# A selective scan and a mixture of experts on one core: decays moved to SBUF, out_proj moved into the scan

## The diff under test

The decays go to a tile of SBUF, dec, instead of PSUM banks 0 to 3. In the banks that this leaves free, TensorE sums during the scan, for each of the eight token tiles, the residual and out_proj of channel blocks 0 to 2; only block 3 is left for afterwards. The layer norms read these sums from PSUM and go by pairs of token tiles; ScalarE applies the second norm. Logits and routing come ahead of the shared expert, whose down products take the tokens as output rows and need no transposes. The index step has three buffers in place of two, and matmuls that only kept TensorE warm are left out of it. The token rows are stored from SyncE's queue, and the last experts are loaded in one go.

```diff
+            dec = sbs("dec", [P, 2, TOK])
...
@@ SyncE: the rows of the tokens stored, the late experts loaded
+            rows_t = rows_d.rearrange("(t p) c -> p t c", p=P)
+            for g in range(NH):
+                ts = slice(g * TPH, (g + 1) * TPH)
+                sp.wait_ge(s_xf, TPH * (g + 1))
+                sp.dma_start(rows_t[:, ts, 0:D], xn2[:, ts, :]).then_inc(s_rows, 16)
...
-            for e in range(SECOND_E, THIRD_E):
-                load_expert(e)
-            sp.wait_ge(s_tp3, NT)
-            for e in range(THIRD_E, E):
+            for e in range(SECOND_E, E):
                 load_expert(e)
...
@@ TensorE
+            def tile_sum(t):
+                return ps[:, t // PAIR, t % PAIR * D:(t % PAIR + 1) * D]
+            def attn_part(q, t):
+                if q == 0:
+                    nc.tensor.matmul(tile_sum(t), idn[:], x1[:, t, :], start=(t % PAIR == 0), stop=False,
+                                     skip_group_check=True)
+                else:
+                    nc.tensor.matmul(tile_sum(t), sz[:, q - 1, t * P:(t + 1) * P], wout[:, q - 1, :], start=False,
+                                     stop=False, skip_group_check=True)
             pe.wait_ge(s_z, NQ)
+            pe.wait_ge(s_x1, NT)
+            pe.wait_ge(s_xdt, 1)
+            pe.wait_ge(s_wout, 32)
...
+                    if k >= 2:
+                        attn_part(q, k - 2)
+                for j in range(1, 4):
                     for k in range(4):
                         c_bcast(4 * j + k, (s_hc, 4 * j + (NS * q + k)))
                         y_add((k - 1) % 4, (s_hc, 4 * j + (NS * q + k)))
                         if k == 2:
                             y_skip(q, j)
-            def out_proj(t, blocks):
-                for q in blocks:
-                    mm = nc.tensor.matmul(ps[:, t, 0:D], sz[:, q, t * P:(t + 1) * P], wout[:, q, :],
-                                          start=(q == 0), stop=(q == NQ - 1))
-                return mm
+                        if k in (1, 3):
+                            attn_part(q, j * PAIR + k // 2)
...
+            def out_proj(t):
+                nc.tensor.matmul(tile_sum(t), sz[:, NQ - 1, t * P:(t + 1) * P], wout[:, NQ - 1, :], start=False,
+                                 stop=True, skip_group_check=True).then_inc(s_o, 1)
...
+            y_add_half(0)
+            y_add_half(1)
+            for t in range(NT):
+                pe.wait_ge(s_yz, NQ + t // TPH)
+                out_proj(t)
+            transpose_xf(0)
+            transpose_xf(1)
...
-                    keep_warm(WARM_STEP, GATE_BANK[0], idn[:], P)
+                    if t == 1:
+                        shared_down(3)
+                    if t == 4:
+                        shared_down(4)
...
+            logits(0)
+            transpose_xf(2)
+            gate_up(0)
+            transpose_xf(3)
+            logits(1)
+            transpose_scores()
+            gate_up(1)
+            gate_up(2)
+            shared_down(0)
+            gate_up(3)
+            shared_down(1)
+            ranks()
+            gate_up(4)
+            shared_down(2)
+            gate_up(5)
             slot_tokens()
             tile_experts()
-            transpose_sums(1)
+            shared_down(5)
+            pe.wait_ge(s_sg, LEAD)
             keep_warm(WARM_TILES, GATE_BANK[0], idn[:], P)
...
@@ ScalarE
-                dst = pair(slot).rearrange("p (b s) -> p b s", b=BATCH)[:, :, 1:SEQ]
+                dst = dec[:, slot, :].rearrange("p (b s) -> p b s", b=BATCH)[:, :, 1:SEQ]
...
+            def norm_x2(g):
+                act.wait_ge(s_nm, g + 1)
+                for t in range(g * PAIR, (g + 1) * PAIR):
+                    nc.scalar.activation(xn2[:, t, :], x_sb[:, t, :], ACT.Identity, scale=rstd2[:, t:t + 1],
+                                         bias=nm2[:, t:t + 1]).then_inc(s_xf, 1)
...
@@ VectorE
-                nc.vector.tensor_tensor_scan(hs[:, slot4, :], pair(slot2), dbu[:, slot4, :], 0.0,
+                nc.vector.tensor_tensor_scan(hs[:, slot4, :], dec[:, slot2, :], dbu[:, slot4, :], 0.0,
...
+            def attn_sum(g):
+                dve.wait_ge(s_o, (g + 1) * PAIR)
+                for t in pair_of(g):
+                    last = nc.vector.bn_stats(stats[:, t, :], ps[:, g, t % PAIR * D:(t % PAIR + 1) * D])
+                after(last)
+                for t in pair_of(g):
+                    last = nc.vector.bn_aggr(mv[:, t, :], stats[:, t, :])
+                last.then_inc(s_var2, 1)
 
             def make_x2(g):
-                for t in range(g * TPH, (g + 1) * TPH):
-                    last = nc.vector.tensor_tensor(x_sb[:, t, :], x_sb[:, t, :], x1[:, t, :], ALU.add)
-                return last
+                ts = slice(g * PAIR, (g + 1) * PAIR)
+                dve.wait_ge(s_sd2, g + 1)
+                after(nc.vector.reciprocal(rstd[:, ts], sd[:, ts]))
+                for t in pair_of(g):
+                    last = nc.vector.scalar_tensor_tensor(out=x_sb[:, t, :], in0=ps[:, g, t % PAIR * D:(t % PAIR + 1) * D],
+                                                          scalar=rstd[:, t:t + 1],
+                                                          in1=x_sb[:, t, :], op0=ALU.mult, op1=ALU.add)
+                after(last)
+                for t in pair_of(g):
+                    last = nc.vector.bn_stats(stats[:, t, :], x_sb[:, t, :])
+                after(last)
+                for t in pair_of(g):
+                    last = nc.vector.bn_aggr(mv2[:, t, :], stats[:, t, :])
+                last.then_inc(s_var3, 1)
...
+            attn_sum(0)
+            attn_sum(1)
+            make_x2(0)
+            make_x2(1)
+            norm2_scales(0)
+            attn_sum(2)
+            norm2_scales(1)
+            attn_sum(3)
+            make_x2(2)
             x_low(0)
-            dve.wait_ge(s_r, 1)
-            moments(lambda t: x1[:, t, :], 1, s_var2)
-            after(norm_sum(1))
-            shared_step(0, 0)
-            after(make_x2(1))
-            moments(lambda t: x_sb[:, t, :], 1, s_var3)
-            shared_step(1, 1)
-            norm_x2(1)
-            shared_step(0, 2)
             x_low(1)
+            make_x2(3)
+            norm2_scales(2)
+            norm2_scales(3)
+            nc.vector.scalar_tensor_tensor(out=nm1[:], in0=mv[:, :, 0], scalar=-1.0, in1=rstd[:], op0=ALU.mult,
+                                           op1=ALU.mult).then_inc(s_m1, 1)
+            x_low(2)
+            x_low(3)
```

More of the change, by code:

```diff
@@ L63 @@
 ROW = D + 2 * E
-EARLY_E, SECOND_E, THIRD_E = 13, 20, 28
+EARLY_E, SECOND_E = 13, 20
 GROUP_E = 4
@@ L76 @@
 ROUTER_BANK = UP_BANK[1]
-LOGIT_BANK = (ROUTER_BANK, 1)
+LOGIT_BANK = (ROUTER_BANK, GATE_BANK[1])
 IN_ORDER = (0, 1, 2, 4, 3, 5, 6, 7)
@@ L85 @@
 WARM_START, WARM_BETWEEN, WARM_IN_PROJ, WARM_SOFTPLUS, WARM_SCAN = 6, 8, 4, 5, 5
-WARM_INDEX, WARM_STEP, WARM_TILES = 8, 2, 12
+WARM_TILES = 8
+OHB = 3
+PAIR = 2
+NPAIR = NT // PAIR
 MARK, NO_SCORE = -3.0e38, 3.0e38
@@ L102 @@
 OFF_IOTA = OFF_LANE64 + 1
-NPAR = OFF_IOTA + 2
+OFF_EPS = OFF_IOTA + 2
+NPAR = OFF_EPS + 1
 def build(nc, x, w_in, params, w_out, e_bias, w_shared, w_exp, ident_d, sel_row_d, sel_c_d, sums_d, iotas_d, out):
@@ L125, in build @@
         nmr = sb("nmr", [P, NT])
+        nm1 = sb("nm1", [P, NT])
+        nm2 = sb("nm2", [P, NT])
         dv = sb("dv", [P, NT, 2])
@@ L319, in build @@
         s_wl = sem("w_low_ready")
-        s_acc = sem("sums_copied")
-        s_tp3 = sem("sums_transposed")
+        s_nm = sem("norm2_scales_ready")
+        s_m1 = sem("norm1_shift_ready")
+        s_x2 = sem("x2_shifted")
+        s_sfc = sem("biased_scores_ready")
         s_ysh = sem("shared_sums_ready")
@@ L574, in y_add_half @@
                                  skip_group_check=True).then_inc(s_y, 1)
[L576 to L590, removed]
             def transpose_xf(g):
-                for t in range(g * TPH, (g + 1) * TPH):
+                for t in range(g * PAIR, (g + 1) * PAIR):
                     pe.wait_ge(s_xf, t + 1)
                     for k in range(KD):
-                        mm = nc.tensor.transpose(ps[:, 2 * k + g, (t % TPH) * P:(t % TPH + 1) * P],
+                        mm = nc.tensor.transpose(ps[:, g, t % PAIR * D + k * P:t % PAIR * D + (k + 1) * P],
                                                  xn2[:, t, k * P:(k + 1) * P], idn[:])
                 mm.then_inc(s_tp2, 1)
+            y_add_half(0)
[5 more added lines that the diff above has]
+            transpose_xf(1)
             def from_parts(dst, high, low, cols, x_wait=None):
@@ L604, in from_parts @@
                 for n, (w, r, k) in enumerate(parts):
[L605 to L608, removed]
+                    if x_wait is not None and n == 0:
+                        pe.wait_ge(s_xh, x_wait)
+                    if x_wait is not None and r is xfl and k == 0:
+                        pe.wait_ge(s_xl, x_wait)
```

(198 more changed lines are left out.)

92 lines of the change are left out of this document (25 added, 67 removed).

## What the kernel has to compute

```python
def ssm(x):                                   # d_inner 512, 16 states
    xn = rmsnorm(x) * norm_w
    x_inner, z = split(xn @ in_proj_w.T)
    xc = silu(causal_conv4(x_inner) + conv_b)
    B, C, dt = split(xc @ x_proj_w.T);  dt = softplus(dt * dt_w + dt_b)
    h_t = exp(dt_t * A) * h_(t-1) + (dt_t * xc_t) * B_t      # for each of the 16 states
    y_t = sum_n(h_t * C_t) + D_param * xc_t
    return (y * silu(z)) @ out_proj_w.T + x
def moe(x):                                   # 32 experts of width 176, top 8, a shared expert of 352
    combine = route(x)                        # top 4 of 8 groups, then top 8, weights scaled by 2.5
    return sum_e(combine[:, e] * expert_e(x)) + shared_expert(x)
x = x + layernorm(ssm(layernorm(x)))
x = x + layernorm(moe(layernorm(x)))
```

## Where the time went without the edit

| | before |
|---|---|
| median of three runs | 624.5 us |
| profiled execution | 622.1 us, span 620.3 us |
| granted TensorE clock, mean | 0.979 |
| busy share PE / DVE / ACT / POOL | 84% / 79% / 49% / 62% |
| scan, first step's start to last product with C | 54.6 to 270.6 us |
| last product with C to the first transpose of an expert tile | 270.6 to 348.1 us |
| expert tiles | from 348.1 us |

### Its profile

One profiled execution on the slowest core, in us unless ns is written; L12 is line 12 of the kernel. 1 busy time (PEld: TensorE's weight loads), 2 busy tenths in 40 slices (PEclk: granted clock), 3 DMA queues, 4 the chain that ended last, 5 costly groups with the idle time before them and its releaser, 6 DMA issues.

```text
span 620.3 us, 9351 instructions
## 1 busy us (share of the span) xinstructions
PE 524.1 (84%) x2673; PEld 283.9 (46%) x2673; DVE 488.1 (79%) x936; ACT 302.4 (49%) x422; POOL 382.9 (62%) x278
## 2 busy tenths in 40 slices
PE   5997877677677767789899889999999999999493
PEld 5753322222223223257578634555555554555272
DVE  5979999999999999978787346767767776777364
ACT  2669433633633323321735545666666666666112
POOL 1706999799799967430210336777777776776343
PEclk9999899999999999999999989999999999999888
DMA  7027400000000000079116295333233332333293
GB/s 211 1 81 296 173 1 1 0 1 0 1 0 1 0 0 0 0 282 386 37 42 249 86 379 217 93 105 111 89 101 106 104 104 93 106 100 97 74 425 113
DMA packets 20329, 66.13 MB, mean 107 GB/s; under 512 B 5276, under 2 KB 8778, under 8 KB 18748
## 3 DMA queue, kind: packets, MB, share of 16 engines
q1 hardware_dynamic: 10508, 42.76, 18.0%
q0 software_dynamic: 7680, 21.51, 11.2%
q10 hardware_dynamic: 2096, 1.31, 0.7%
HBM read 54.75 MB, written 12.91 MB: 109 GB/s over the span
## 4 chain that ended last, share of the span: by engine, by line
PE 38%; DVE 11%; issue 7%; DMA 7%; POOL 5%; ACT 1%; SPq 1%; DVEq 0%; POOLq 0%; ACTq 0%
PE ps L758 13%; PE ps L781 11%; PE ps L771 4%; DVE hs L1336 3%; POOL dbu L1099 3%; DMA yall<-expert_rows 3%; DMA xg<-token_rows,gidx 3%; DVE hs L1330 3%; PE ps L745 3%; PE ps L609 2%; PE ps L651 2%; PE ps L567 1%; PE ps L455 1%; POOL expert_rows L1178 1%; POOL xg L1171 1%
## 5 line engine op out<-in xcount | busy, mean ns | idle before, releaser
L1099 POOL TENSOR_TENSOR dbu<-dtu,bbc 128x1024 f32<-128x1024 f32 x63 | 147.9, 2375 | 34.9 <-DVE dtu L1346 21.6
L1330 DVE TENSOR_TENSOR_SCAN hs<-ps,dbu 128x1024 f32<-128x1024 f32 x64 | 145.5, 2275 | 1.5 <-ACT ps L914 1.0
L914 ACT ACTIVATE ps<-dt,a_sb 128x1020 f32<-128x1020 f32 x64 | 71.2, 1114 | 124.4 <-DVE hs L1330 124.1
L1042 ACT COPY second<-wexp 128x1216 f32 x80 | 96.5, 1206 | 57.2 <-PE ps L781 57.1
L537 PE MATMUL ps<-hs,idn 128*128 128x512 f32 x252 | 121.8, 606 | 1.6 <-DVE sz L1340 1.6
L1178 POOL DMA_INDIRECT expert_rows<-yb,sidx x80 | 81.2, 1015 | 49.3 <-issue 30.1
L758 PE MATMUL ps<-wexp,xt 128*64 x320 | 109.0, 462 | 1.9 <-ACT xt L1028 1.2
L758 PE MATMUL ps<-second,xt 128*64 128x352 f32 x320 | 109.0, 463 | 0.0
L1171 POOL DMA_INDIRECT xg<-token_rows,gidx x80 | 78.2, 978 | 48.4 <-issue 20.7
L525 PE MATMUL ps<-c,selc 96*128 96x512 bf16 x128 | 39.1, 387 | 58.0 <-DVE hs L1336 58.0
L781 PE MATMUL ps<-wexp,hT 88*64 x320 | 86.8, 395 | 0.0
(11 more groups left out here) (213 smaller groups left out, 779.9 us busy)
## 6 DMA issues: line engine op xcount, KB each, us to landing
wexp<-w_exp SPq DMA_DIRECT2D x32, 608.0 KB, 10.3
bbc<-b_scratch SPq DMA_DIRECT2D x4, 2048.0 KB, 7.1
yall<-expert_rows SPq DMA_DIRECT2D x8, 1024.0 KB, 12.3
xg<-token_rows,gidx POOLq DMA_INDIRECT x80
expert_rows<-yb,sidx POOLq DMA_INDIRECT x80, 2.4
wraw<-w_shared SPq DMA_DIRECT2D x3, 384.0 KB, 3.5
x_sb<-x SPq DMA_DIRECT2D x2, 512.0 KB, 4.5
win<-w_in SPq DMA_DIRECT2D x2, 512.0 KB, 7.8
```

The lines of the kernel that those rows point to most:

```text
L914: nc.scalar.activation(dst, src, ACT.Exp, scale=sc).then_inc(s_da, 1)
L1042: nc.scalar.copy(second[:, j % WBUF, :], wexp[:, bass.ds(at, WE)]).then_inc(s_sec, 1)
L1099: nc.gpsimd.tensor_tensor(dbu[:, slot, :], dtu[:, q % 2, :], src, ALU.mult).then_inc(s_dbu, 1)
L1330: nc.vector.tensor_tensor_scan(hs[:, slot4, :], pair(slot2), dbu[:, slot4, :], 0.0, ALU.mult, ALU.add).then_inc(s_scan, 1)
```

## Measured

The edit cost 13.9% of the run time.

The changed kernel takes 711.73 us (median of four runs, 710.16 to 713.4); the kernel before, measured beside it, takes 625.27 us (median of four), and the ratio is 1.1388 with a 95% interval of 1.1337 to 1.1439. The profiled execution spans 710.2 us against 620.3.

| kernel | up to the first scan step | scan | scan's end to first expert tile | tiles to the end | span |
|---|---|---|---|---|---|
| before | 54.6 | 216.0 | 77.5 | 272.2 | 620.3 |
| changed | 56.1 | 306.0 | 74.7 | 273.4 | 710.2 |
| before, decays in SBUF alone | 54.1 | 305.9 | 77.5 | 275.1 | 712.6 |
| changed, dbu by memset | 53.9 | 230.5 | 74.4 | 273.7 | 632.5 |
| changed, decays in PSUM again | 55.7 | 216.0 | 82.2 | 273.3 | 627.2 |

What follows compares the result with a forecast made beforehand. VectorE set the scan's pace before; with decays in SBUF, its scan steps and GpSimd's instructions would alternate. 624.5 + 100 for the turns - 13 behind the scan gave about 712 us, range 675 to 735.

Steps and rivals of the forecast that it cites:

- The main cause: In the scan, VectorE's scan step with two SBUF inputs and GpSimd's instructions take turns, whole instructions at a time.
- The row that carried it: Just before the scan, VectorE's product of two SBUF tiles: 1.23 us with GpSimd quiet, 2.56 us inside GpSimd's first product.
- The price of the turns: Scan stretch: GpSimd's 180.38 us plus scans' 145.5 us, 326 us, say 316 with handovers, 100 us more than before.
- handovers: In the scan, changes of turn between VectorE and GpSimd overlap a little, taking 326 us to say 316.
- the products with C hide behind GpSimd's turns: In the scan, VectorE's products with C read PSUM and so run during GpSimd's turns.
- The gain behind the scan: Between scan and first expert tile, 77.50 us before: 8 to 18 us saved, 13 in the middle.
- the stretches that the forecast left as they were: The expert tiles stay as they are; the sum has no term for the time before the scan.
- The way to the other side: Scan and GpSimd share reads element by element; scan stays 216 us, time near 611; faster by over 0.5% given 0.06.

## Review

### Why the prediction was right, and where its terms were off

**The main cause: the scan step takes turns with GpSimd once both its inputs lie in SBUF.** The forecast said that moving the decays from PSUM to SBUF would make VectorE's scan step and GpSimd's products alternate instead of overlap. That held. With this move alone, made in the kernel before, the scan stretch went from 216.0 to 305.9 us and the kernel took 714.74 us against 624.03 us beside it; with the decays put back into PSUM in the changed kernel, the stretch returned to 216.0 us and the kernel took 629.62 us. With GpSimd's 63 products replaced by memsets of 0.95 us the decays could stay in SBUF: the scan step's record was back at 2.28 us and the stretch at 230.5 us. The Trainium skill ("SBUF — State Buffer", "Who interferes with whom") has this as a rule for two SBUF inputs against a reading GpSimd instruction; these runs show it for tensor_tensor_scan.

**The row that carried it.** Before the scan, one VectorE product of two SBUF tiles took 1.23 us when GpSimd was quiet and 2.56 us when it started inside an instruction of GpSimd's. The excess of 1.33 us is about what was left of GpSimd's instruction. That alone doesn't tell turns from sharing, since two instructions that shared evenly would each take about twice as long as well. What tells them apart in that trace is which of GpSimd's products grew (start us, us; VectorE's ran from 51.88 to 54.44 us):

```profile
51.00 2.35 POOL L1099 TENSOR_TENSOR dbu<-dtu,bbc 128x1024 f32<-128x1024 f32 x1 [21.64 <-DVE dtu L1346]
...
53.31 3.34 POOL L1099 TENSOR_TENSOR dbu<-dtu,bbc 128x1024 f32<-128x1024 f32 x1
```

GpSimd's first product, into which VectorE's came, kept its 2.35 us; the second, which came while VectorE's was under way, grew to 3.34 us. With even sharing the first would have grown. So each waited for the one ahead of it, and none was slowed while it ran.

**The price of the turns was put a little high: 100 us, measured 90.0.** The sum of all GpSimd instructions of the stretch (180.38 us) and all scan steps (145.5 us) is 326 us, and 10 us were taken off for handovers. Measured are 306.0 us. A scan step with its product dbu takes 4.30 us where the two alone make 4.61 us, so each pair overlaps by about 0.3 us: over 64 pairs that is 20 us, not 10. Checked the other way, GpSimd has 78 instructions in the stretch for 64 scan steps: 64 pairs of 4.30 us and 14 turns of about 2.33 us left over make 308 us. That the products with C hide behind GpSimd's turns was right: they kept their 1189 ns and add nothing.

**The gain behind the scan was put too high: 13 us, measured 2.8** (77.5 to 74.7 us). This is the term that was mis-sized most, in proportion: the forecast summed what would get shorter (out_proj, the norms by pairs, routing first, no warming matmuls) and put nothing against it for the shared expert's work that moves into the gaps. The start of routing did move, from 39.9 to 30.7 us after the scan's end, but 9.2 us of lead became 2.8:

- In routing 3 us went again. From its start to the first index matmul took 20.3 us before and 23.3 us after, since five of the six gating products of the shared expert now fall inside it, three before, and two of them wait for TensorE. Two rows of the changed kernel's timeline show these waits, 1.87 and 1.22 us; before it was one of 0.66 us:

```profile
404.19 0.69 DVE L1443 TENSOR_TENSOR hbuf<-ps,sg 128x512 f32<-128x512 f32 x1 [1.87 <-PE ps L628]
...
409.09 0.69 DVE L1443 TENSOR_TENSOR hbuf<-ps,sg 128x512 f32<-128x512 f32 x1 [1.22 <-PE ps L628]
```

- In the index step (13.3 us before, 15.6 after) 2.3 us went: the small matmuls that had kept TensorE warm there (0.45 us in each of eight steps, 3.6 us) left, but two of the shared expert's down products came in, 2.65 and 2.63 us in the chain of waits, and behind the first of them that chain ran for 1.5 us through ScalarE, which makes rows for the next matmuls.
- Between the index step and the tiles (4.1 us before, 5.2 after) another 1.1 us went: the last down product, 2.86 us, stands there in place of 1.02 us of transposes, and the warming matmuls took 0.73 us less.

The three down products were dear because TensorE's granted clock was at 0.50 under all of them. Earlier in the same stretch a down product of the same 12 matmuls took 1.43 us at 1.00. The chain of waits of the changed kernel (start us, us, what) and the windows of these four products:

```profile
404.10 1.43 PE ps L710 x12
...
418.65 2.65 PE ps L710 x12
...
425.39 2.63 PE ps L710 x12
...
432.12 2.86 PE ps L710 x12
```

```profile
core 0: us, PE busy (x) PEld busy (x) DVE busy (x) ACT busy (x) POOL busy (x), PEclk, DMA share, GB/s
404.10:405.50 1.40, 1.40 (x13) 1.33 (x13) 1.31 (x2) 0.00 (x0) 1.14 (x1) 1.00 0.00 0
418.65:421.05 2.40, 2.40 (x12) 2.33 (x11) 1.70 (x4) 0.00 (x0) 0.00 (x0) 0.50 1.02 422
425.39:427.79 2.40, 2.40 (x12) 2.33 (x11) 1.61 (x5) 1.29 (x2) 0.00 (x0) 0.50 0.00 0
432.12:434.72 2.60, 2.60 (x12) 2.60 (x13) 0.54 (x2) 0.84 (x1) 1.56 (x2) 0.50 0.00 0
```

By these numbers the low clock costs an estimated 2.65 + 2.63 + 2.86 - 3 x 1.43 = 3.9 us on the path to the tiles. The kernel before, with its warming matmuls between the index steps, had 1.00 there. No run put them back in the changed kernel, so that their removal let the clock fall is likely but not shown. With 28 small matmuls put only into the pauses of the norms, the clock held at 1.00 there and the stretch fell from 74.7 to 72.1 us; these three down products still took 2.65, 2.63 and 2.86 us. By this estimate the clock in both places together is 6.5 of the 10.2 us by which the gain fell short.

**The two misses cancelled, and that the time was met so closely is luck.** The forecast was 712 us and 711.73 were measured, while the loss was put 10.0 us too high and the gain 10.2 us too high. The gain from out_proj itself was real: with the sums of residual and out_proj put back behind the scan, and the new order kept, the stretch took 82.2 us, so moving them is worth 7.5 us, while the rest of the change costs 4.7 us there. From the median before, 624.5 + 90.0 - 2.8 makes 711.7 us; the two traced executions differ by 89.9 us, since the stretches that the forecast left as they were came out 1.5 and 1.2 us longer, which is within what they differ by from trace to trace.

**The way to the other side did not open.** It was that scan and GpSimd share reads element by element and the stretch stays at 216 us. The measured stretch of 306.0 us, at 4.30 us for each step and its product dbu, leaves no room for that.

### What to carry to other kernels

Where VectorE and GpSimd run side by side, count the SBUF inputs of each VectorE instruction: here, beside GpSimd products that read SBUF, the scan step with one input in PSUM overlapped with them, and with both in SBUF the times added up, less about 0.3 us for a pair of turns. PSUM banks that look like storage may be what keeps two engines apart, so price the loss of that before using the banks for something else. And when work is taken off a stretch, look at what moves into the gap, at the order in which the engines will meet it, and at the clock it will meet there, before counting the gain.

### What the runs showed of the hardware that was not expected

TensorE's granted clock was at 0.50, its 1.2 GHz level, from 377 to 387 us in the changed kernel; it fell during a wait of 4.42 us for the layer norms. In the kernel before, where out_proj filled that place, it was 1.00. The Trainium skill, in "TensorE: Matmul & The Clock Gate", Part 1, says that the throttled clock is the default and that activity releases it; with 28 small matmuls in the pauses the clock held at 1.00 and the stretch fell by 2.6 us. The filling has its own price: with 58 of them the stretch took 75.5 us, so they cost as much as the clock gave back.

In the index step the clock fell from 1.00 to 0.50 at about 418 us. TensorE had been busy for 0.17 of the 3.00 us from 413 to 416 us, but from 416 to 422 us it was shown busy for 5.95 of 6.00 us, and the mean clock was 0.72. So a high busy share is no sign of a clock at 1.00; what made it fall there the runs don't show.

A GpSimd record, and a VectorE one, goes on while the instruction waits for its turn (a scan step 3.26 us in place of 2.28, a product dbu 4.31 in place of 2.33): both engines looked busy for over 95% of a scan in which each was held up for a large part of the time. The busy share alone would have read as more work.
